# A decoder whose selective scan takes its input products from two PSUM banks, and leaves 6 of 16 output products to GpSimd

## What was changed

The input product of a state is written to `u_ps`, a tensor of its own that fills two banks of PSUM (1024 columns of float32), and the scan reads it there and writes `hs` in SBUF. So the input product waits for the scan before it, and the scan now waits for the addition three states back. All other TensorE results share 6 banks where they had 8. For the states 1, 3, 6, 8, 11 and 13 of every sequence VectorE makes no output product: ScalarE copies the spread row C from PSUM to one of two SBUF rows (`Cs`) and frees the bank, and GpSimd multiplies `hs` by it in place before it adds. Also, GpSimd's addition no longer waits for the next state's scan. `xrT` and `x1T`, the transposed inputs of stages N and A, are now the same buffer, with a wait in each of the two copies that fill it. One more wait orders the load of `bo3`. The tables of order of all engines, and of the banks, are new; the diff shows the first line of each old and new table only.

```diff
--- before.py
+++ after.py
@@ -64,6 +64,7 @@
           + K2_FILLS + V2_FILLS)
 SETUP = EARLY + STAGED[:2] + MERGES["mo"] + STAGED[2:]
 SLOTS = 4
+GPSIMD_OUT = (1, 3, 6, 8, 11, 13)
 NR = 6
 
 
@@ -90,79 +91,81 @@
 
 
 SP_ORDER = """
-    L:2 B0 Z:3 B0 B1 Z:8 A1 B1 Z:7 A1 Z:7 A2 Z:6 A2 Z:14 X0 B2:2 X0 Z F0 X1 A3:2 F0:2 X1 F0 A4:2 B3:2 F0:4 X2 F1 X2
...
+    L Z B0 Z L Z:5 B0 B1:2 Z:4 A1 Z:5 A1 Z:3 A2 Z:16 B2 Z A2 Z:10 X0 B2 X0 A3:2 F0:6 X1:2 A4 B3 A4 B3 F0:2 F1:4 X2 F1
...
 """
 POOL_ORDER = """
-    A0:5 Z:2 A0 A1 B0 D0 S0:4 A1:4 S0:4 A1 S0:4 A2 B1 S0:4 D1 Z A2:2 E0 A2:2 S1:4 A2 S1:3 X0:4 A3 S1:2 B2 S1 X0 S1:6
...
+    A0:5 Z A0 A1 Z B0 D0 S0:5 A1:4 S0:8 A1 A2 S0:7 B1 S0:2 E0 Z A2:2 D1 A2 S1 A2 S1:9 X0 A2 X0:3 S1 A3 S1:3 X0 S1:2 B2
...
 """
 ACT_ORDER = """
-    A0 Z:5 A0:8 Z A0:2 Z:2 A0:2 Z A0:14 Z B0:3 A1 Z:4 N0 Z A1 N0 A1 N0:3 Z:2 D0:3 A1 Z:2 S0 Z S0:2 A1:4 Z:4 S0:2 A1:2
...
+    Z A0 Z A0:3 Z:3 A0:9 Z:4 A0:14 Z:2 B0 Z:2 B0:2 A1:4 Z:2 N0 Z:2 A1 N0:2 Z N0 A1 N0 A1 D0:2 A1 D0 Z:4 S0 Z:3 S0 A1:2
...
 """
 DVE_ORDER = """
-    A0 Z:5 A0 Z:5 A0:4 Z:4 A0:6 Z:7 A0:2 A1:2 B0:9 N0:3 D0 S0:3 A1 S0 A1:2 S0:2 A1 S0:3 A1 S0:3 A1 S0:2 A1:3 S0:2 A1
...
+    Z:6 A0:2 Z:4 A0:2 Z A0:2 Z:3 A0:5 Z A0 Z:4 A0:2 A1 B0 A1 B0:6 Z:2 B0:2 N0:2 A1:3 N0 A1 D0 S0:6 A1 S0:2 A1 S0:3
...
 """
 PE_ORDER = """
-    A0 Z:11 A0 Z A0:6 Z:4 A0:2 Z:4 A0:4 Z:4 A0:9 Z A0 A1 Z:2 B0 Z B0:6 A1 B0:4 A1 B0:2 A1 Z:2 N0:5 Z N0 Z D0:2 A1 Z:2
...
+    Z:9 A0 Z A0 Z A0:3 Z A0:3 Z:4 A0:2 Z:5 A0:4 Z:3 A0:9 Z A0 A1 Z:3 B0 Z B0:5 A1 B0 Z B0:3 A1 B0 A1 B0:2 A1:2 Z N0 Z
...
 """
 BANKS = """
-    0123456701234567 0142356701462703 1504316257046312 5704631270456204 5620546321074312 5067432150674350
...
+    0123450123435012 3401253403140235 1403514023510423 5104231045324103 2410231023102354 2031542031051043
...
 """
 
 
@@ -179,7 +182,7 @@
 
 
 
-PLACE, _turns = {}, [0] * 8
+PLACE, _turns = {}, [0] * 6
 _bank = iter("".join(BANKS.split()))
 NETS, HALVES, PTS = [], [], []
 for _s, _b, _n in coming(PE_ORDER):
@@ -274,9 +277,11 @@
             cut = ROWS["router_b"][0] if name == "router_b" else ROWS["node_b"][0] - EXPERTS
             return Rows[:, a - cut:z - cut]
 
-        ps = ctx.enter_context(nc.psum_tensor("ps", [P, 8, 512], fp32))
-
-        x1T = sb("x1T", [P, ND, T]); x2T = sb("x2T", [P, ND, T]); xrT = sb("xrT", [P, ND, T])
+        ps = ctx.enter_context(nc.psum_tensor("ps", [P, 6, 512], fp32))
+        u_ps = ctx.enter_context(nc.psum_tensor("u_ps", [P, NM, T], fp32))
+
+        x1T = sb("x1T", [P, ND, T]); x2T = sb("x2T", [P, ND, T]); xrT = x1T
+        Cs = sb("Cs", [P, 2, T])
         xr = x2T
         qT = sb("qT", [P, M0, T])
         OT = qT
@@ -339,7 +344,7 @@
         Kip = Rs[:, 5, 0].rearrange("p (m b j) -> p m b j", m=M0, b=NB); bv = Rs[0:KEYS, 5, 1]
 
 
-        full = [sem(f"full{k}") for k in range(8)]; free = [sem(f"free{k}") for k in range(8)]
+        full = [sem(f"full{k}") for k in range(6)]; free = [sem(f"free{k}") for k in range(6)]
         loaded = {s: sem(f"{s}_loaded") for s in ("first", "cols", "lora", "wq", "keys", "values", "wo", "experts",
                                                    "mamba", "rows", "biases", "second", "nets")}
         xa_loaded = sem("xa_loaded"); xs_loaded = sem("xs_loaded")
@@ -362,9 +367,9 @@
         conv_ready = sem("conv_ready"); xs_ready = sem("xs_ready")
         bc_hi = sem("bc_hi"); dbc_ready = sem("dbc_ready"); bc3_ready = sem("bc3_ready")
         sp_ready = sem("sp_ready"); dt_ready = sem("dt_ready"); dA_ready = sem("dA_ready")
-        scan_done = sem("scan_done"); acc_ready = sem("acc_ready"); added = sem("added"); y_ready = sem("y_ready")
+        scan_done = sem("scan_done"); u_ready = sem("u_ready"); weighted = sem("weighted"); acc_ready = sem("acc_ready"); added = sem("added"); y_ready = sem("y_ready")
         sel_ready = sem("sel_ready"); selT_ready = sem("selT_ready"); max3_ready = sem("max3_ready")
-        dve_link = {s: sem(f"dve_link_{s}") for s in "ZABNDSEXF"}; dve_alone = sem("dve_alone"); pe_alone = sem("pe_alone")
+        dve_link = {s: sem(f"dve_link_{s}") for s in "ZABNDEXF"}; dve_alone = sem("dve_alone"); pe_alone = sem("pe_alone")
         act_link = sem("act_link")
 
         def bank(s, b, name):
@@ -436,6 +441,7 @@
                 sp.wait_ge(split_ready, 1)
                 sp.dma_start(b_all.rearrange("s r f -> r s f"), b3[:]).then_inc(split_stored, 16)
                 sp.wait_ge(split_stored, 16)
+                sp.wait_ge(padded, 1)
                 sp.dma_start(bo3[0:3].rearrange("s n f -> s (n f)"), b_all[:, 24:28].rearrange("s r f -> s (r f)")).then_inc(bo_loaded, 16)
                 yield "splits"
                 for n, name in enumerate(STAGED):
@@ -603,11 +609,16 @@
                     if n == 0:
                         po.wait_ge(acc_ready, b + 1)
                     po.wait_ge(*emptied("S", b, f"bc{n}"))
+                    h = hs[:, (NS * b + n) % 3]
+                    if n in GPSIMD_OUT:
+                        i = len(GPSIMD_OUT) * b + GPSIMD_OUT.index(n)
+                        po.wait_ge(scan_done, NS * b + n + 1)
+                        nc.gpsimd.tensor_tensor(h, h, Cs[:, i % 2:i % 2 + 1].broadcast_to([P, NM, T]), ALU.mult).then_inc(weighted, 1)
+                        yield f"out{n}"
+                        po.wait_ge(weighted, i + 1)
                     if n:
                         po.wait_ge(added, NS * b + n)
-                    if n + 1 < NS:
-                        po.wait_ge(scan_done, NS * b + n + 2)
-                    nc.gpsimd.tensor_tensor(acc[:], acc[:], hs[:, (NS * b + n) % 3], ALU.add).then_inc(added, 1)
+                    nc.gpsimd.tensor_tensor(acc[:], acc[:], h, ALU.add).then_inc(added, 1)
                     yield f"add{n}"
 
             def pool_E(b):
@@ -692,6 +703,8 @@
 
             def act_A(b):
                 act.wait_ge(*filled("A", b, "x1T"))
+                if b >= 2:
+                    act.wait_ge(*filled("N", b - 2, "skip1"))
                 copy(x1T[:].rearrange("p k t -> p (k t)"), bank("A", b, "x1T")).then_inc(free_of("A", b, "x1T"), 1)
                 yield "x1T"
                 for g in range(4):
@@ -755,6 +768,8 @@
 
             def act_N(b):
                 act.wait_ge(*filled("N", b, "xrT"))
+                if b + 1 < NB:
+                    act.wait_ge(*filled("A", b + 1, "q3"))
                 copy(xrT[:].rearrange("p k t -> p (k t)"), bank("N", b, "xrT")).then_inc(free_of("N", b, "xrT"), 1)
                 yield "xrT"
                 if b == 0:
@@ -821,6 +836,13 @@
                         last = nc.scalar.activation(dA[:, n % 2, m, 1:T], d[:, m, 1:T], ACT.Exp, scale=Aneg[:, m, n:n + 1])
                     last.then_inc(dA_ready, 1)
                     yield f"dA{n}"
+                    if n in GPSIMD_OUT:
+                        i = len(GPSIMD_OUT) * b + GPSIMD_OUT.index(n)
+                        act.wait_ge(u_ready, k + 1)
+                        if i >= 2:
+                            act.wait_ge(weighted, i - 1)
+                        copy(Cs[:, i % 2], bank("S", b, f"bc{n}")[:, T:2 * T]).then_inc(free_of("S", b, f"bc{n}"), 1)
+                        yield f"C{n}"
 
             def act_X(b):
                 if b == 0:
@@ -1123,8 +1145,6 @@
                 yield "dtx"
 
             def dve_S(b):
-                link = tools("S")
-
                 def bc(n):
                     return bank("S", b, f"bc{n}").rearrange("p (s t) -> p s t", s=2)
 
@@ -1133,9 +1153,10 @@
                     dve.wait_ge(*filled("S", b, f"bc{n}"))
                     if n == 0:
                         dve.wait_ge(dt_ready, 2 * b + 2)
-                    if k >= 3:
-                        dve.wait_ge(added, k - 2)
-                    link(vec.tensor_tensor(hs[:, k % 3], dtx[:], bc(n)[:, 0:1, :].broadcast_to([P, NM, T]), ALU.mult))
+                    if k:
+                        dve.wait_ge(scan_done, k)
+                    vec.tensor_tensor(u_ps[:], dtx[:], bc(n)[:, 0:1, :].broadcast_to([P, NM, T]), ALU.mult).then_inc(u_ready, 1)
+                    dve.wait_ge(u_ready, k + 1)
 
                 states_input(0)
                 yield "in0"
@@ -1143,12 +1164,17 @@
                     h = hs[:, (NS * b + n) % 3]
                     h1 = h.rearrange("p m t -> p (m t)")
                     dve.wait_ge(dA_ready, NS * b + n + 1)
-                    vec.tensor_tensor_scan(h1, dA[:, n % 2].rearrange("p m t -> p (m t)"), h1, 0.0, ALU.mult, ALU.add)\
+                    if NS * b + n >= 3:
+                        dve.wait_ge(added, NS * b + n - 2)
+                    vec.tensor_tensor_scan(h1, dA[:, n % 2].rearrange("p m t -> p (m t)"),
+                                           u_ps[:].rearrange("p m t -> p (m t)"), 0.0, ALU.mult, ALU.add)\
                         .then_inc(scan_done, 1)
                     yield f"scan{n}"
                     if n + 1 < NS:
                         states_input(n + 1)
                         yield f"in{n + 1}"
```

(52 more changed lines are left out.)

52 lines of the change are left out of this document (30 added, 22 removed).

## What the kernel has to compute

```python
x = _layernorm(x + _L0_attn_ref(x, filt))             # long convolution
x = _layernorm(x + _L0_xattn_ref(x, ctx_768, ...))    # 16 heads of 64, low-rank terms
x = _layernorm(x + _L0_ffn_ref(x, ...))               # 8 experts, top 2
x = _layernorm(x + _L1_attn_ref(x, ...))              # the recurrence, below
x = _layernorm(x + _L1_xattn_ref(x, ctx_768, ctx_768, ...))   # 16 heads of 16
x = _layernorm(x + _L1_ffn_ref(x, ...))               # three tree networks, then attention
...
# _L1_attn_ref
A = -jnp.exp(A_log)
delta = jax.nn.softplus(x @ wd1.T @ wd2.T + wd2_b)
Bm = x @ wb.T
Cm = x @ wc.T
def step(h, inp):                # for each row in time; h is 512 x 16
    xt, dt, bt, ct = inp
    A_bar = jnp.exp(dt[..., None] * A)
    h = A_bar * h + (dt * xt)[..., None] * bt[:, None, :]
    y = jnp.einsum('ben,bn->be', h, ct)
    return (h, y)
...
y = y + x * W_D
y = y * jax.nn.silu(skip)
return resid + y @ out_w.T
```

## The kernel as it stood

| what | value |
| --- | --- |
| time, median of 3 runs (lowest to highest) | 1341.06 us (1339.34 to 1343.47) |
| profiled execution: its own time | 1341.39 us |
| profiled execution: its span | 1339.6 us |
| its mean granted TensorE clock | 0.944 of full speed |
| TensorE (PE) busy | 1198.9 us, 89% |
| VectorE (DVE) busy | 1060.5 us, 79% |
| ScalarE (ACT) busy | 783.2 us, 58% |
| GpSimd (POOL) busy | 491.6 us, 37% |

### Profiler output for the unedited kernel

How to read it: one execution, slowest core, us unless ns; L and a number is a source line. 1 busy time by engine, 2 the same in 40 slices (tenths; PEclk the granted TensorE clock), 3 DMA queues, 4 the chain that set the end, 5 groups by cost and what they waited for, 6 DMA issues and landing times.

```text
span 1339.6 us, 19635 instructions
## 1 busy us (share of the span) xinstructions
PE 1198.9 (89%) x6865; PEld 947.1 (71%) x6865; DVE 1060.5 (79%) x1653; ACT 783.2 (58%) x2300; POOL 491.6 (37%) x269
## 2 busy tenths in 40 slices
...
GB/s 213 135 33 85 124 49 76 48 121 35 62 1 36 93 95 1 87 64 111 46 45 92 88 40 51 103 156 32 2 110 64 95 13 129 64 110 95 71 95 40
DMA packets 87088, 100.75 MB, mean 75 GB/s; under 512 B 32205, under 2 KB 73396, under 8 KB 86991
## 3 DMA queue, kind: packets, MB, share of 16 engines
...
## 4 chain that ended last, share of the span: by engine, by line
PE 58%; DVE 25%; issue 10%; ACT 3%; DMA 2%; SPq 2%; POOL 0%; DVEq 0%; POOLq 0%; ACTq 0%
PE ps L1603 9%; PE ps L1614 5%; DVE hs L1146 5%; PE ps L1452 4%; PE ps L1369 4%; DVE hs L1138 3%; DVE hs L1153 3%; PE ps L1616 2%; PE ps L1396 2%; PE ps L1340 2%; PE ps L1470 2%; DVE Rs L934 2%; PE ps L1536 2%; PE ps L1378 2%; PE ps L1509 2%
## 5 line engine op out<-in xcount | busy, mean ns | idle before, releaser
L610 POOL TENSOR_TENSOR acc<-acc,hs 128x1024 f32<-128x1024 f32 x128 | 304.8, 2381 | 492.6 <-DVE hs L1146 477.2
L1146 DVE TENSOR_TENSOR_SCAN hs<-dA,hs 128x1024 f32<-128x1024 f32 x128 | 301.8, 2358 | 3.4 <-ACT dA L821 3.2
L821 ACT ACTIVATE dA<-dt,Aneg 128x255 f32<-128x255 f32 x512 | 215.3, 502 | 38.2 <-DVE hs L1146 34.7
L1603 PE MATMUL ps<-x5T,FW 128*128 128x256 f32 x768 | 197.0, 390 | 5.5 <-DMA FW<-in_fw 4.5
L1603 PEld LDWEIGHTS ps<-x5T,FW 128*128 128x128 f32 x768 | 135.4, 195 | 42.6 <-issue 7.5
L1138 DVE TENSOR_TENSOR hs<-dtx,ps 128x1024 f32<-128x1024 f32 x128 | 153.4, 1198 | 10.0 <-PE ps L1500 9.6
L1153 DVE TENSOR_TENSOR hs<-hs,ps 128x1024 f32<-128x1024 f32 x128 | 155.5, 1215 | 2.1
L1614 PE MATMUL ps<-hid,FW 128*128 128x256 f32 x512 | 116.5, 380 | 2.2 <-issue 2.2
L555 POOL TENSOR_TENSOR rstd<-var,half 128x2 f32<-128x2 f32 (+1 forms) x48 | 36.8, 766 | 197.9 <-DVE var L930 196.8
L884 ACT ACTIVATE hid<-ps 128x512 f32<-128x512 f32 x96 | 56.0, 597 | 89.3 <-PE ps L1604 89.2
L1614 PEld LDWEIGHTS ps<-hid,FW 128*128 128x128 f32 x512 | 95.7, 190 | 17.0 <-issue 4.7
...
## 6 DMA issues: line engine op xcount, KB each, us to landing
...
```

What stands on the lines that cost most here:

```text
L610: nc.gpsimd.tensor_tensor(acc[:], acc[:], hs[:, (NS * b + n) % 3], ALU.add).then_inc(added, 1)
L821: last = nc.scalar.activation(dA[:, n % 2, m, 1:T], d[:, m, 1:T], ACT.Exp, scale=Aneg[:, m, n:n + 1])
L1146: vec.tensor_tensor_scan(h1, dA[:, n % 2].rearrange("p m t -> p (m t)"), h1, 0.0, ALU.mult, ALU.add)\
L1603: mm(h, FW1[:, k, m * P:(m + 1) * P], x5T[:, k], start=k == 0, stop=False)
```

## Expected

The prediction took VectorE and TensorE, both near full in the long middle, as the bound, with TensorE carrying most of the chain. It summed 1341 - 19 - 12 + 8 = 1318 us, between 1294 and 1345 us 8 times in 10.

## Timing with the edit

Run time went up by 1.2%.

| what | before | after |
| --- | --- | --- |
| time, median | 1340.20 us | 1354.78 us |
| lowest to highest | 1339.30 to 1343.47 us | 1352.82 to 1364.12 us |
| span of the profiled execution | 1339.6 us | 1352.4 us |
| first scan starts, last `hs` product ends | 141.8, 1209.0 us | 159.2, 1206.1 us |

The changed kernel is slower: the ratio is 1.0119, with a 95% interval of 1.009 to 1.0149, 14.6 us by the medians (4 runs each).

The account below looks back on a forecast made before the run.

Parts of the forecast that it names:

- VectorE's relief: Long middle: 58 us less VectorE work, on the chain about a third of the time, worth about 19 us directly.
- earlier inputs to TensorE and the new orders: Removed VectorE work delivers inputs to TensorE earlier; with the new orders, 12 us gained.
- fewer banks and more dependencies: 6 banks instead of 8 for TensorE's results, buffer shared by two stages, input product tied to scan before: 8 us lost.
- the low clock and the 34 us of idle time of one stretch: TensorE in 300 to 500 us: granted clock of 0.91 and 34 us idle, cited for the 12 us gain.
- the 58 us of multiplications that left VectorE: Stage S: 48 of 128 multiplications by C leave VectorE, 48 x 1.215 = 58 us less.
- The strongest way to the other side: TensorE waits 0.37 us longer for banks in some hundred pieces, 37 us; about 1355 us; slower by over 0.3%: 0.16.

## Afterwards

### Why the prediction was wrong

The main cause of the slower kernel is what was changed around GpSimd's multiplications: fewer banks of PSUM for TensorE's results, new orders of loads and work, and more dependencies. With these 48 multiplications put back on VectorE and all else kept, the kernel took 1369.9 us, about 30 us more than the 1340.2 us of the kernel before, and the multiplications on GpSimd gave back 15 us of it. The prediction's sum had a gain of 19 us for VectorE's relief, a gain of 12 us for earlier inputs to TensorE and the new orders, and a loss of 8 us for fewer banks and more dependencies. The gain of 12 us is the step that failed.

- **GpSimd's multiplications, forecast as 19 us gained on the path: about right.** With the same 48 multiplications made by VectorE the changed kernel takes 1369.9 us against 1354.8, so they are worth 15 us (14 by the ratios, give or take 7). Their effect in the stretch from the first scan to the last product was 19 us (1066.0 to 1046.9 us), but start and end together became 6 us longer.
- **The six banks, the shared buffer and the tied input product, forecast as 8 us lost: about right for the banks, not measured for the other two.** Under the new orders, with GpSimd's additions cut short, the same code took 1345.4 us with six banks and 1337.9 with eight, 7.5 us. The low price is probably that of orders written for six: in the kernel before, one bank fewer of eight cost 52 us.
- **Earlier inputs for TensorE and the new orders, forecast as 12 us gained: wrong, and the step that failed.** The prediction named the low clock and the 34 us of idle time of one stretch, but worked the 12 us out from neither, and had no row for the new orders at all. Earlier inputs were real: with the orders kept, the relief of VectorE cut TensorE's idle time in the middle from 116.2 to 101.8 us. But that gain lies within the 15 us above and not beside them. What is left for the new orders and the rest is 14.6 + 15 - 7.5 = 22 us lost. The three prices come from different kernels, so that sum is an estimate, good to some 8 us. Of it 9 us are shown: the new order of SyncE puts 12 loads, not needed yet, between the two halves of the value tile V of the first sequence; TensorE idled 12.2 us for it, and with that entry moved the span is 9.0 us shorter (1352.4 to 1343.4). The remaining 13 us or so lie in the new orders, ScalarE's copies, the buffer shared by two stages, the tied input product or their combination; no run took them apart, and this part of the cause stays open.
- **The windows show where the new orders lost.** Before and after, TensorE's idle time in the middle is 101.8 us, and 113 of its 5706 matmuls had moved out, 54 of them ahead of the first scan and 60 behind the last one (the counts differ by one at the cuts). They came back as 17.5 us more at the start, with the wait of 12.2 us for V among them, and 15.7 us more at the end, where TensorE is nearly alone: VectorE is busy 22.5 of the last 147.5 us. This move isn't the relief's doing: the kernel with the multiplications back on VectorE has it too (5598 matmuls in a middle of 1066.0 us, against 5706 in 1067.3 us). That the moved matmuls cost their full length is read from these windows and was not tested by itself.
- **Of the 58 us of multiplications that left VectorE only 34 us were seen in its busy time,** although the scans saved another 10. GpSimd is busy 96 us longer and other VectorE instructions ran into it. A product of 128x4 elements (the expert gates) took 346 ns in the mean before and 1155 ns after, a comparison of 128x90 took 278 and then 1001 ns, and the normalisation's scaling went from 52.2 to 60.0 us in 96 instructions. In the trace after, the four of these products that overlapped a GpSimd instruction took 2146 ns in the mean and the four others 164; of the comparisons, three took 2323 and five 208; of the scalings, 26 took 1380 and 70 took 405:

```profile
L934 DVE TENSOR_SCALAR Rs<-Rs,mv,rstd 128x256 f32<-128x256 f32 x96 | 52.2, 586 | 5.4 <-POOL rstd L555 5.1
L1058 DVE TENSOR_TENSOR tw<-top,tr 128x4 f32<-128x4 f32 x8 | 2.8, 346 | 0.3
L1201 DVE TENSOR_SCALAR dec<-sc 128x90 f32<-128x90 f32 x8 | 2.2, 278 | 0.3
```

```profile
L956 DVE TENSOR_SCALAR Rs<-Rs,mv,rstd 128x256 f32<-128x256 f32 x96 | 60.0, 669 | 6.2 <-POOL rstd L561 5.8
L1080 DVE TENSOR_TENSOR tw<-top,tr 128x4 f32<-128x4 f32 x8 | 9.2, 1155 | 0.3
L1227 DVE TENSOR_SCALAR dec<-sc 128x90 f32<-128x90 f32 x8 | 8.0, 1001 | 0.3
```

- **The strongest way to the other side was put at 1355 us, by 37 us more of waits for banks.** That the time came out there is luck, as the mechanism came true only in part: TensorE's idle time that ended with a bank's release rose by about 10 us in the middle, from about 24 to about 34, while its waits for data fell from about 65 to about 53 us. VectorE's saving did not become idle time, either: it was worth 15 us.
